# Two mixed layers on one core: expert rows summed in DRAM, and expert steps in two parts over seven pairs

### Which function is being tuned?

```python
# attention: 16 heads, two linear recurrences over gated slots, then gate and output product
o = o * rsqrt(mean(o*o) + EPS) * g_norm_weight
o = (o * (g * sigmoid(g))).reshape(b, t, VALUE_DIM) @ Wo
# experts: 64, the best 8 for each token
probs = softmax(x @ gate_w.T)
topk_w, topk_idx = top_k(probs, 8)
for each expert e with weight column c:
    acc = acc + c[:, None] * ((silu(x @ w13_e[:128].T) * (x @ w13_e[128:].T)) @ w2_e.T)
```

### Which lines change?

Steps are cut into two parts, part 0 (transposes, gate and up) and part 1 (down, output), and the 132 parts are dealt evenly over 107 tiles: from the second tile of pair 1 to the fourth tile of the second loop of pair 7. Each expert's rows are weighted when they are copied out of PSUM, by a weight that comes along with the gathered token row, and two indirect DMAs add them to the tokens' rows of `y_sum` in DRAM. After the last one `y_sum` is read back (1 MB) and added to `acc`. Empty list places point at spare rows behind the tokens. The gathers of results, `slot_weights` and the 64 adds are gone.

```diff
+WX = D + E0
+    tiles = [(p, s) for p in range(FIRST_EXPERT_PAIR, NP) for s in range(2 * TT)]
+    tiles = tiles[1:len(tiles) - 2 * TT + LAST_EXPERT_TILE]     # LAST_EXPERT_TILE = 12
+    n = 2 * (E0 + 2)
+    parts = {tile: [] for tile in tiles}
+    for j in range(n):
+        parts[tiles[j * len(tiles) // n]].append((j // 2, j % 2))
...
 # sync: stores of y_rows are gone
-                        sp.dma_start(rows.rearrange("(h p) d -> p h d", h=2), y_sb[0:HC, e % 2, :, :]).then_inc(s_yst[e % 2], 16)
+            sp.dma_start(y_sum[0:T, :].rearrange("(p c) d -> p (c d)", p=P), zeros).then_inc(s_zero, 16)
+            sp.dma_start(xn_rows[0:T, D:WX].rearrange("(c p) e -> p c e", p=P), prob[:]).then_inc(s_probd, 16)
...
+            sp.wait_ge(s_ys, 1 + E0)
+            for i in range(2):
+                sp.wait_ge(s_yst[i], 32 * (E0 // 2))
+            sp.dma_start(moe, y_sum[0:T, :].rearrange("(c p) d -> p c d", p=P)).then_inc(s_moe, 16)
...
 # gpsimd: in place of gather_results
+            def add_results(n):
+                pool.wait_ge(s_ye, n + 2)
+                if n:
+                    pool.wait_ge(s_yst[(n - 1) % 2], 32 * ((n - 1) // 2 + 1))
+                for h in range(2):
+                    g.indirect_dma_start(y_sum, bass.IndirectOffsetOnAxis(ap=idx[0:HC, 2 * n + h:2 * n + h + 1], axis=0),
+                                         y_sb[0:HC, n % 2, h, :], None, compute_op=ALU.add).then_inc(s_yst[n % 2], 16)
...
                 for s in range(2 * TT):
+                    for i in pair.steps(s, 0):
+                        if i + RING - 1 < E0:
+                            gather_tokens(i + RING - 1)
+                    for i in pair.steps(s, 1):
+                        if i >= 2:
+                            add_results(i - 2)
...
 # tensor
+                    for i in pair.steps(s, 0):
+                        if 1 <= i <= E0:
+                            gate_up_s(i - 1)
+                    for i in pair.steps(s, 1):
+                        if i >= 2:
+                            down_s(i - 2)
...
 # vector
+            def keep_weights(n):
+                dve.wait_ge(s_T, n + 1)
+                V.tensor_copy(slot_w[0:HC, n % 4, :].unsqueeze(2), xg[0:HC, n % RING, :, D + n:D + n + 1]).then_inc(s_keep, 1)
...
             def expert_y(n):
                 dve.wait_ge(s_ys, n + 2)
-                dve.wait_ge(s_yst[n % 2], (n // 2 + 1) * 16)
-                V.tensor_copy(y_sb[0:HC, n % 2, :, :], YB[0:HC, :].rearrange("p (h d) -> p h d", h=2)).then_inc(s_ye, 1)
+                if n >= 2:
+                    dve.wait_ge(s_yst[n % 2], n // 2 * 32)
+                dve.wait_ge(s_keep, n + 1)
+                for h in range(2):
+                    last = V.tensor_scalar(y_sb[0:HC, n % 2, h, :], YB[0:HC, h * D:(h + 1) * D],
+                                           slot_w[0:HC, n % 4, h:h + 1], 0.5, ALU.mult, ALU.mult)
+                last.then_inc(s_ye, 1)
...
                 if pair.last:
                     root_mean_square(pair, 1)
+                    dve.wait_ge(s_moe, 16)
+                    dve.wait_ge(s_gD, pair.taken(pair.use("wo", 3))[1])
+                    link(V.tensor_tensor(acc[:], acc[:], moe, ALU.add))
                     normalise(pair, 1)
```

More of the change, by code:

```diff
@@ L27 @@
 EP = E0 + 4
-FIRST_EXPERT_PAIR, FIRST_COMBINE_PAIR = 1, 6
+FIRST_EXPERT_PAIR, LAST_EXPERT_TILE = 1, 12
+WX = D + E0
 def expert_steps():
[L33 to L36, removed]
+    tiles = [(p, s) for p in range(FIRST_EXPERT_PAIR, NP) for s in range(2 * TT)]
[4 more added lines that the diff above has]
+        parts[tiles[j * len(tiles) // n]].append((j // 2, j % 2))
+    return parts
 STEP_AT = expert_steps()
@@ L79, in __init__, with steps @@
         self.first, self.last = off == 0, off == NP - 1
[L80 to L85, removed]
+        self.experts = off >= FIRST_EXPERT_PAIR
+    def steps(self, s, part):
+        return [i for i, p in STEP_AT.get((self.off, s), ()) if p == part]
     def at(self, per, k):
@@ L120, in build @@
 def build(nc, x, wqks, wvg, wo, gnw, gate0, w0, wqkv, wsw, gate1, w1, out):
-    xn_rows = nc.dram_tensor("xn_rows", (T, D), F32, kind="Internal").ap()
-    y_rows = nc.dram_tensor("y_rows", (JUNK + 1, D), F32, kind="Internal").ap()
+    xn_rows = nc.dram_tensor("xn_rows", (T + CAP, WX), F32, kind="Internal").ap()
+    y_sum = nc.dram_tensor("y_sum", (T + CAP, D), F32, kind="Internal").ap()
     xn_rows1 = nc.dram_tensor("xn_rows1", (T, D), F32, kind="Internal").ap()
@@ L184, in build @@
         fits = sb0("fits", TT, E0)
-        row_i = sb0("row_i", TT, 8, dt=I32)
+        token_m = sb0("token_m", TT)
         over_p = sb0("over_p", 1)
@@ L209, in build @@
         sc16 = sb0("sc16", 16)
-        room = sb0("room", RING * (WROW + 2 * D))
+        room = sb0("room", RING * (WROW + 2 * WX))
+        slot_w = sb0("slot_w", 4, 2)
+        empty = sb0("empty", P)
+        spare = sb0("spare", P)
         wex = room[:, 0:RING * WROW].rearrange("p (r n) -> p r n", r=RING)
-        xg_room = room[:, RING * WROW:RING * (WROW + 2 * D)]
+        xg_room = room[:, RING * WROW:RING * (WROW + 2 * WX)]
         xg = xg_room.rearrange("p (r h d) -> p r h d", r=RING, h=2)
         xgT = sb0("xgT", 2, KD, CAP)
-        yg = room[:, 0:2 * TOP0 * D].rearrange("p (a b d) -> p a b d", a=2, b=TOP0)
+        moe = room[:, 0:TT * D].rearrange("p (c d) -> p c d", c=TT)
         eT = sb0("eT", T)
@@ L282, in build @@
             s_gfull s_gD s_gA s_e s_eb s_rT s_sc s_mask s_out s_okD s_oA s_st s_stc s_sub s_pv s_th s_ms s_pw s_on
-            s_att s_chosen s_rank s_slot s_xnd s_zero s_rowhot s_colhot s_list0 s_colid s_idx s_flag s_flagi
-            s_T s_Te s_gus s_sl s_hs s_ys s_ye s_cadd s_w8
+            s_att s_chosen s_rank s_slot s_xnd s_zero s_rowhot s_colhot s_list0 s_colid s_idx s_flag s_flagi s_prob s_probd s_keep s_moe
+            s_T s_Te s_gus s_sl s_hs s_ys s_ye s_w8
             s_qkv s_qkve s_qms s_qpw s_thw s_wvv s_t3 s_t3e s_rqk s_done s_gates s_tick s_wh s_wl s_xh s_xl
@@ L290, in build @@
          s_ms, s_pw, s_on, s_att, s_chosen, s_rank, s_slot, s_xnd, s_zero, s_rowhot, s_colhot, s_list0, s_colid, s_idx,
-         s_flag, s_flagi, s_T, s_Te, s_gus, s_sl, s_hs, s_ys, s_ye, s_cadd, s_w8,
+         s_flag, s_flagi, s_prob, s_probd, s_keep, s_moe, s_T, s_Te, s_gus, s_sl, s_hs, s_ys, s_ye, s_w8,
          s_qkv, s_qkve, s_qms, s_qpw, s_thw, s_wvv, s_t3, s_t3e, s_rqk, s_done, s_gates, s_tick, s_wh, s_wl, s_xh, s_xl,
@@ L297, in build @@
         s_yst = [sem(f"s_yst{i}") for i in range(2)]
-        s_yg = [sem(f"s_yg{i}") for i in range(4)]
         s_bx = [sem(f"s_bx{i}") for i in range(RX)]
@@ L324, in _ @@
             sp.dma_start(gate1_sb[:], gate1).then_inc(s_gate[1], 16)
-            sp.wait_ge(s_c, 5)
-            sp.dma_start(y_rows[JUNK:JUNK + 1, :], pbd[0:1, 0, :, :].rearrange("p a b -> p (a b)")).then_inc(s_zero, 16)
             sp.wait_ge(s_xn, TT)
-            sp.dma_start(xn_rows.rearrange("(c p) d -> p c d", p=P), xn[:]).then_inc(s_xnd, 16)
+            sp.dma_start(xn_rows[0:T, 0:D].rearrange("(c p) d -> p c d", p=P), xn[:]).then_inc(s_xnd, 16)
             for e in range(RING):
@@ L349, in body @@
                 for s in range(2 * TT):
[L350 to L354, removed]
-                        sp.dma_start(rows.rearrange("(h p) d -> p h d", h=2), y_sb[0:HC, e % 2, :, :]).then_inc(s_yst[e % 2], 16)
-                        if e + RING < E0:
+                    for i in pair.steps(s, 1):
+                        if 2 <= i < E0 + 2 - RING:
+                            e = i - 2
+                            sp.wait_ge(s_ys, e + 2)
                             sp.wait_ge(s_we[e % RING], experts_loaded(e))
                             sp.dma_start(wex[:, e % RING, :], w0[e + RING]).then_inc(s_we[e % RING], 16)
-            for off in range(NP):
+            body(Pair(0))
+            sp.wait_ge(s_c, 5)
+            zeros = pbd[:].rearrange("p c h t -> p (c h t)")
+            sp.dma_start(y_sum[0:T, :].rearrange("(p c) d -> p (c d)", p=P), zeros).then_inc(s_zero, 16)
+            for rows, n in ((y_sum, D), (xn_rows, WX)):
+                sp.dma_start(rows[T:T + CAP, :].rearrange("(h p) d -> p h d", h=2),
+                             zeros[0:HC, 0:2 * n].rearrange("p (h d) -> p h d", h=2)).then_inc(s_zero, 16)
+            sp.wait_ge(s_prob, 1)
+            sp.dma_start(xn_rows[0:T, D:WX].rearrange("(c p) e -> p c e", p=P), prob[:]).then_inc(s_probd, 16)
+            for off in range(1, NP):
                 body(Pair(off))
@@ L364, in _ @@
                 sp.wait_ge(s_we[e], 16 * (E0 // RING))
-            for i in range(4):
-                sp.wait_ge(s_yg[i], 16 * TOP0 * TT // 4)
+            sp.wait_ge(s_ys, 1 + E0)
+            for i in range(2):
+                sp.wait_ge(s_yst[i], 32 * (E0 // 2))
+            sp.dma_start(moe, y_sum[0:T, :].rearrange("(c p) d -> p c d", p=P)).then_inc(s_moe, 16)
             sp.wait_ge(s_att, 1)
@@ L423, in _ @@
```

(90 more changed lines are left out.)

### What did one profiled run look like?

One profiled execution on the slowest core, in us unless ns is written; L12 is line 12 of the kernel. 1 busy time (PEld: TensorE's weight loads), 2 busy tenths in 40 slices (PEclk: granted clock), 3 DMA queues, 4 the chain that ended last, 5 costly groups with the idle time before them and its releaser, 6 DMA issues.

```text
span 1103.9 us, 16510 instructions
## 1 busy us (share of the span) xinstructions
PE 955.6 (87%) x5540; PEld 818.4 (74%) x5540; DVE 693.6 (63%) x1413; ACT 390.4 (35%) x1135; POOL 413.9 (37%) x387
## 2 busy tenths in 40 slices
PE   3878798999899999989998997787659689999997
PEld 3656686888798788968887875565448578887786
DVE  5778666545554554466455566666466867655687
ACT  2334421443243234324432431330325545553221
POOL 3100540343145024404531075375120576662770
PEclk9988988999999899999999998998868689999999
DMA  5000130562165036405531332122056146685441
GB/s 194 34 1 11 40 90 1 147 185 84 33 185 174 26 92 187 137 1 161 181 103 33 101 116 70 45 71 74 0 211 262 52 144 181 183 150 120 141 141 39
DMA packets 63333, 115.91 MB, mean 105 GB/s; under 512 B 9489, under 2 KB 36242, under 8 KB 63250
## 3 DMA queue, kind: packets, MB, share of 16 engines
q1 hardware_dynamic: 47890, 77.06, 21.4%
q0 software_dynamic: 15360, 37.77, 13.5%
HBM read 88.57 MB, written 26.22 MB: 104 GB/s over the span
## 4 chain that ended last, share of the span: by engine, by line
PE 68%; DVE 18%; issue 5%; ACT 4%; DMA 2%; POOL 2%; DVEq 0%; POOLq 0%; ACTq 0%
PE bank L620 13%; PE bank L674 8%; PE bank L707 6%; PE bank L682 5%; PE bank L1013 5%; PE bank L730 4%; PE bank L870 3%; PE bank L1026 3%; PE bank L772 2%; PE bank L845 2%; PE bank L696 2%; DVE pbd L1549 2%; PE bank L775 2%; PE bank L848 2%; PE bank L851 2%
## 5 line engine op out<-in xcount | busy, mean ns | idle before, releaser
L485 POOL DMA_INDIRECT room<-xn_rows,idx x128 | 120.0, 938 | 352.1 <-PE bank L664 296.8
L568 POOL DMA_INDIRECT xn<-xn_rows,row_of x80 | 86.2, 1078 | 42.8 <-PE bank L1003 28.6
L674 PE MATMUL bank<-xgT,room 128*128 128x192 f32 x512 | 97.2, 335 | 0.0
L674 PEld LDWEIGHTS bank<-xgT,room 128*128 128x128 f32 x512 | 90.0, 196 | 5.1
L1484 DVE TENSOR_TENSOR masked<-bank,causal 128x256 f32<-128x256 f32 x128 | 53.5, 420 | 60.4 <-PE bank L730 60.0
L492 POOL DMA_INDIRECT room<-y_rows,row_i x64 | 64.9, 1015 | 35.6 <-issue 20.8
L1162 ACT ACTIVATE th<-bank 128x512 f32<-128x512 f32 x32 | 19.1, 598 | 156.3 <-PE bank L620 156.3
L1013 PE MATMUL bank<-wres,room 128*128 x320 | 67.7, 335 | 5.6 <-ACT room L1260 5.6
L1440 DVE COPY y_sb<-bank 96x512 f32<-96x512 f32 x64 | 43.9, 687 | 41.0 <-PE bank L682 41.0
L682 PE MATMUL bank<-room,hT_s 128*96 128x256 f32 x256 | 67.2, 386 | 0.3 <-DVE hT_s L1435 0.3
L845 PE MATMUL bank<-v_sb,masked 128*128 128x128 f32 x256 | 50.9, 286 | 19.1 <-DVE masked L1484 13.6
(11 more groups left out here) (297 smaller groups left out, 2549.5 us busy)
## 6 DMA issues: line engine op xcount, KB each, us to landing
room<-in_w SPq DMA_DIRECT2D x64, 384.0 KB, 3.8
y_rows<-y_sb SPq DMA_DIRECT2D x64, 192.0 KB, 2.2
wres<-in_w SPq DMA_DIRECT2D x4, 2560.0 KB, 19.6
y_rows<-room SPq DMA_DIRECT2D x80, 128.0 KB, 2.7
wvg_sb<-in_wvg SPq DMA_DIRECT2D x8, 512.0 KB, 5.9
wqks_sb<-in_wqks SPq DMA_DIRECT2D x8, 384.0 KB, 5.7
wst<-in_wsw SPq DMA_DIRECT2D x8, 384.0 KB, 3.2
xn_rows<-xn SPq DMA_DIRECT2D x2, 1024.0 KB, 11.6
```

What stands on the lines that cost most here:

```text
L485: g.indirect_dma_start(xg[0:HC, n % RING, h, :], None, xn_rows, bass.IndirectOffsetOnAxis(ap=idx[0:HC, 2 * n + h:2 * n + h + 1], axis=0)). ...
L568: g.indirect_dma_start(bx[:, n % RX, :], None, xn_rows1, bass.IndirectOffsetOnAxis(ap=row_of[:, n:n + 1], axis=0)).then_inc(s_bx[n % RX], 16)
L674: last = mm(GU[:, gu * CAP:(gu + 1) * CAP], wex[:, n % RING, w:w + P], xgT[:, n % 2, k, :], start=k == 0, stop=k == KD - 1)
```

### What were the times without the change?

| | |
|---|---|
| median of 3 runs | 1099.83 us |
| profiled execution, own time | 1105.66 us |
| its span | 1103.9 us |
| granted TensorE clock, mean | 0.938 |
| busy: TensorE, its weight loads, VectorE | 955.6, 818.4, 693.6 us |
| busy: ScalarE, GpSimd | 390.4, 413.9 us |

### What happened to the run time?

Slower: a run takes 5.5% more time than it did.

The kernel became slower: 1157.83 us (median of 4 runs, 1155.72 to 1160.41) against 1105.59 us of the kernel before in the same comparison (4 runs), ratio 1.0554, 95% interval [1.0497, 1.0611]. The ratio is of fast runs alone, of which the kernel before had two in this comparison (1094.55 and 1099.83 us), so it is above the 1.047 of the medians. The profiled execution took 1155.72 us, its span is 1154.0 us.

The account below looks back on a forecast made before the run. TensorE was taken to bound the kernel where it has expert work, until the last pair ends. 26 us gained, less 4 at the end and 7 for lateness, is 15 us: 1085 us, 8 times in 10 between 1060 and 1125.

Parts of the forecast that it names:

- some 26 us to gain in the pairs: TensorE's idle time: pairs 6 and 7 down to 6 idle us each gives 22 us, pair 1 some 4.
- the end costs 4 us: After the last product: two row adds, a 1 MB read, one 128x2048 add, mostly hidden by four tiles without experts; 4 us.
- a step takes 5.0 us of GpSimd: In the loops: four indirect DMAs a step, one every 1.25 us, against steps about every 5.3 us.
- lateness costs 1 us a pair, 7 in all: GpSimd falls behind in each first loop, so the power or a free output buffer comes late; 7 us lost.
- slow landing would make it slower: Adds landing in 6 us: GpSimd over 7 us a step, VectorE stalls in every loop, about 1150 us; slower by over 2%: 0.22.

### Why was the prediction wrong?

The prediction said 1085 us, 15 less than before: 26 us gained in the pairs, 4 lost at the end, 7 lost because GpSimd falls behind. The kernel took 1157.83 us, 52 more than the 1105.59 of the kernel before. The main cause is GpSimd's in-order queue: adding rows in DRAM by indirect DMAs fills it in the loops, by waits until an add has landed (with the odd experts' rows added to a second array, so that no add waits for the one before it, the kernel took 1108.2 us, 50 us less) and by an issue half as long again as that of a gather (with plain indirect writes in place of those adds it took 1070.45 us, another 38 us less).

The term of the sum that failed is the lateness: 7 us were counted, and it measured 82 (with plain stores from SyncE in place of the adds the kernel took 1076.17 us). Two steps made it so small: the price of an add in GpSimd's time was taken from a gather, and the wait for the landing was put at nothing.

Windows of pairs 1 to 7 in the kernel before, in the changed kernel and with the plain indirect writes (length; busy us and count of TensorE, its weight loads, VectorE, ScalarE, GpSimd; granted clock; DMA share; GB/s):

```profile
119.00:792.00 673.00, 603.13 (x3563) 520.04 (x3561) 391.62 (x705) 222.85 (x670) 247.68 (x226) 0.96 0.32 96
...
121.00:841.00 720.00, 606.54 (x3566) 525.20 (x3565) 362.13 (x744) 224.39 (x672) 377.19 (x290) 0.93 0.36 83
...
119.00:757.00 638.00, 583.23 (x3566) 509.08 (x3564) 360.32 (x746) 223.59 (x672) 308.55 (x290) 0.98 0.31 94
```

The loss is idle time of TensorE: 113.5 us in the changed kernel against 69.9 before, while its busy time is only 3 us longer.

- **That there was some 26 us to gain in the pairs: the gain was there, by another sum.** With the adds replaced by plain stores from SyncE, and the dealing over seven pairs kept, the kernel took 31 us less than the kernel before, measured beside it at 1107.42 us, ratio 0.9705 [0.9636, 0.9773]; with plain indirect writes 37 us less, ratio 0.9672 [0.961, 0.9733]. The sum had 22 for this (26 less the end) and counted TensorE's idle time alone. By the windows, the plain writes gain only 15 us of idle time (54.8 against 69.9), and 20 us of TensorE's busy time, for the same products, at a granted clock of 0.98 instead of 0.96. For this second term the sum had nothing; that the two together come near the forecast is partly luck. Why the granted clock is higher there isn't shown.
- **That the end costs 4 us: too high.** VectorE waited 2.53 us for the 1 MB and added it in 2.29 us, 4.8 us together, but before the change it waited 3.04 us at that place for the last power, which now runs meanwhile. From the last step before the power to the scaling by it lie 5.03 us against 3.22: the end costs 1.8 us.
- **That a step takes 5.0 us of GpSimd: the step that failed first.** It took the 1.25 us from one gather to the next as the price of all four indirect DMAs. The trace after shows 6.07 us for a step: gathers follow one another by 1.25 us, adds by 1.78 us. The prediction counted a step every 5.3 us in the loops, which 5.0 just fits and 6.07 doesn't. With plain writes, which do cost 5.0 us a step, VectorE still waited 14.2 us for the power. The Trainium skill, DMA: Bandwidth & Descriptors, section SWDGE vs HWDGE vs iDMA, says that for DMAs issued by GpSimd a processor core computes the descriptors in software; the trace agrees in that GpSimd is busy for each issue, 0.93 us without the add and 1.46 us with it. The page gives no figure for the add.
- **That lateness costs 1 us a pair, 7 in all: mis-sized by far.** VectorE waited for the late power for 43.8 us, up to 11.7 us in a pair, TensorE 14.3 us for late split weights, VectorE 54.1 us for output buffers. With only the power moved from tile 7 to tile 2 in the queue the kernel took 1126.76 us, 31 us less: an operation of 3 us, needed at once in the middle of the pair, stood behind a backlog that nobody needed soon. The backlog is paid for at the end of the first loop and in the middle. From TensorE's last score product of the first loop to the first of the second lie 50 to 55 us in pairs 2 to 6 of the changed kernel and 40 to 43 with the plain writes; the second loops, from their first to their last such product, take 21 to 23 us in both.
- **That slow landing would make it slower: right in kind, wrong in its condition.** It was put as the case of an add that lands in 6 us, at about 1150 us. The adds land in 3.4 us, and still 53.7 us of waits arose, so that the 1150 lies near the measured time is partly luck. 37.1 of the 53.7 us, 12 waits of 22, come where two experts' adds follow each other in the queue with no gather between; the other 10 waits, 16.6 us, come behind gathers or a split. By the program's own dealing 12 of the 25 tiles with two parts hold part 1 of a step and part 0 of the next; GpSimd's code issues the gathers of part 0 first, so the add moves up to the next tile's add. That this order makes most of the waits is read from the code and the trace; another order wasn't tried. The wait itself can't just be dropped: the Trainium skill, DMA: Bandwidth & Descriptors, Rules for kernel authors, says that an accumulating DMA reads its destination and writes it later, with nothing held in between, so that a write of another that lands in between is lost, and tells to wait for the semaphore. No run here shows a lost addition, as every run kept the wait or took other bytes.

Shown are the two parts of the main cause and the path through the power. Not settled: whether the plain writes gain by the shorter issue alone or also by the reading of old rows that they spare; why the plain stores from SyncE take 6 us more than the plain indirect writes (the intervals overlap); and how far a kernel with two sums, the power early and both arrays read back at the end would get, which wasn't tried.

### What carries over to other kernels?

Before work is moved to an engine that issues in order, count that engine's time a step in the form it will really have (an adding indirect DMA is not a gather), against the time of the step and not of the span: GpSimd was only 47% busy here, and full wherever it mattered. Put short operations with a deadline ahead of bulk issues in such a queue. Where adds to the same bytes have to wait for each other, alternate between two destinations so that the landing time lies under the next issue; the two have then to be added at the end, which no run here did.

### What did the runs show of the hardware?

Two indirect DMAs with the same lists of 96 rows of 1 KB differ in GpSimd's time by what they do at the other end: 1.46 us when the rows are added in DRAM (median 1458 ns), 0.93 us when they are written (934 ns), about as much as a gather by the same lists (0.92 us for rows of 1 KB before the change, 0.96 for rows of 1.25 KB after it). The add's landing is nearly as quick as a gather's, 3.4 against 3.0 us. What made adds dear was not a slow landing but the issuing engine and the order that adds must keep.
